# Attention and gated feed-forward on 8 cores: the first pair of heads and the first step in a written-out order, rotary angles summed by the matrix engine, and the last pair with its upper half first

## The chip, the cores and the metric

One Trainium2 chip, 8 cores. Every core runs the same program on its own batch row; no core talks to another. The metric is device time in microseconds (us) of the slowest core, median of the runs; a profiled execution has its own time and a span (first to last instruction) for every core.

## The reference, cut to what matters

For each batch row x (512 tokens, width 256):

```
x = x + layernorm(attention(layernorm(x)))
x = x + layernorm(ffn(layernorm(x)))
```

The attention has 16 heads of complex width 64. With `phase = cos(t*omega) + i sin(t*omega)`:

```
q, k, v = cproj(Wq), cproj(Wk), cproj(Wv)
qr, kr = q * phase, k * phase
E = exp(clip(-mu * |ti - tj|, -30, 0));  s = real(qr . conj(kr))
maha = max(|q|^2 + E*E*|k|^2 - 2*E*s, 0) / V          # V = a function of E*E
logits = coef * log1p(maha / nu) - 0.5 * 64 * log(V)   # causal
out = softmax(logits) @ v;  y = concat(real, imag) @ Wo
```

The feed-forward is `silu(x Wg) * (x Wu)`, times Wd, with integer weights scaled by 1/127. All arithmetic is float32; the projections split a float32 weight into a high and a low part.

## The kernel before, in words

There is no scheduler. Each engine's order is written out by hand, and semaphores tie the five queues together: TensorE (`pe`), VectorE (`dve`), ScalarE (`act`), GpSimd (`pool`) and SyncE (`sp`, which issues nearly all DMAs).

The 16 heads are worked in 8 steps of a pair (g = 0 to 7). Within a step a head (`hh` = 0 or 1) has four row tiles n = 0 to 3 of width 512, 384, 256 and 128, because of the causal mask. For each tile `scores` (PE, bank `ps`) is multiplied by a decay table (`decay`, DVE, L1361), combined with the key term (`distance`, DVE, L1370; its input `ek` is `decay_norm` of POOL, L489), then `log` (ACT, L1027), `logits` (DVE, L1376), `exp` (ACT, L1035), `turn` (PE transposes, L687), `keep_turned` (ACT, L1042), `attend` (PE, L698), `keep_y` (ACT) and `out_project` (PE, L710), and `add_output` (DVE, L1397) gathers the result. A pair's projections (`project`, L632), their squares (`square`, ACT, L1012) and their rotation (`rotate` on DVE, L1224, then `rotated` on POOL, L480) run one step ahead.

Weights come by DMA into `w_raw`, two buffers deep. `high_qk` and `high_v` (ACT, L323) make the high part, `low_qk` (DVE) and `low_v` (POOL, both L327) the low part. `high_qk(2)` converts the weights of pair 2, which `load_weights(2)` brings (L349 issues it).

Ahead of step 0 stands a prologue. The head parameters `hp` and frequencies `om` are loaded by two small DMAs of ACT's queue. From `hp` come decay vectors (`v_e`, `v_e2`, `v_t3`) on 80 partitions. SP writes them to memory (L388, L393) and reads them back as tables with a step of one element from partition to partition (`first_tables`, L358): first the E and E*E tables of pairs 0 and 1 (2 MB), then, after `v_t3`, their third table (1 MB). Only after those does SP issue `load_weights(2)`. Its order is the program order, and each of its DMAs uses one queue.

The rotary tables of pairs 0 and 1 (`ropes` 0 and 1) and of pairs 2 to 7 (ropes 2, 3, 4, stored to memory and loaded back) are made from angles: POOL makes the whole turns (`whole_turns`, L333 and L335), DVE takes three passes (`angles`, L340, L342, L344), ACT takes sines. In step 0 and the prologue PE has filler matmuls (`keep_busy`, L735).

The last pair has its own code behind the loop: `last_attend`, `last_project` (PE), `last_y` (ACT), `last_output` (DVE), and from there the upper half of the rows (tokens 256 to 511) is fed to the layer norms and the feed-forward first (`first_norm`, `residual`, `second_norm`, `f_transposes`, `gate_up`, `down`).

Of the kernel before, what the change touches and what calls it, by code (L numbers as in the profile page):

```python
# [19 lines left out]
Step = namedtuple("Step", "g par slot old nxt over")  # L20
# [3 lines left out]
H, DH = 16, 64  # L24
# [39 lines left out]
def build(nc, x_d, wqkv_d, wo_d, omega_d, par_d, wg_d, wu_d, wd_d, out_d):  # L64
    ctx = ExitStack()
    with ctx:
# [33 lines left out]
        ident = sb("ident", [P, P])  # L100
        heads = sb("heads", [P, HH, P])
# [68 lines left out]

        last_po = [[pa[1], po], [ps[1], pa[0]]]
# [26 lines left out]
        rot_dve = sem("rot_dve")  # L198
# [3 lines left out]
        sin_act = sem("sin_act")  # L202
# [74 lines left out]
        def steps():  # L277
            return [Step(g=g, par=g % 2, slot=g % 2, old=g > 0, nxt=g + 1 < G, over=g <= 1) for g in range(G)]
# [18 lines left out]
        def width(n):  # L297
            return (TILES[n] + 1) * P

# [36 lines left out]

        def angles(dve, k):
            z, rdy = ropes[k], ang_rdy[k]
            dve.wait_ge(rdy, 2)
            dve.scalar_tensor_tensor(z.ang, tokens, z.om, z.turns, ALU.mult, ALU.add).then_inc(rdy, 1)  # L340
            dve.wait_ge(rdy, 3)
            dve.scalar_tensor_tensor(z.ang, z.turns, REST / TURN, z.ang, ALU.mult, ALU.add).then_inc(rdy, 1)  # L342
            dve.wait_ge(rdy, 4)
            dve.tensor_scalar(z.ang, z.ang, 3.1415925, -3.1415925, ALU.min, ALU.max).then_inc(rdy, 1)  # L344

        @block.sync
        def _(sp):
# [12 lines left out]
            def store_rope(k):  # L360
                z = ropes[OWN + k]
                sp.wait_ge(sin_act, 3 * OWN + 4 * k + 4)
# [66 lines left out]
        def _(pool):  # L429


            credit(pool, (ek_pool, 8), (sum_pool, 2 + 1), (rot_pool[0], 4 + 2), (rot_pool[1], 4 + 2))
            pool.iota(tokens, pattern=[[1, N]], base=0, channel_multiplier=0,
# [15 lines left out]

            pool.wait_ge(om_in, 16)  # L450
# [60 lines left out]

            first_low_qk(0)
            first_real(0, 0)
            pool.wait_ge(sq_act, c0[4] + 4)
            pool.tensor_tensor(sq[:, 1, 0, :], sq[:, 1, 0, :], sq[:, 1, 1, :], ALU.add).then_inc(sum_pool, 1)
            pool.wait_ge(sum_pool, c0[2] + 2)
            first_real(1, 0)
            pool.wait_ge(first_tab[0][0], 32)
            decay_norm(c0, 0, 0, 0)
            first_low_qk(1)  # L520
            first_real(0, 1)
# [3 lines left out]
            low_v(0)  # L525
            decay_norm(c0, 0, 2, 0)
            for k in range(OWN + 1, OWN + ROPES - 1):
                whole_turns(pool, k)

            for it in steps():  # L530
# [55 lines left out]
        def _(pe):  # L586
# [3 lines left out]
            pe.wait_ge(consts, 10)  # L590
# [77 lines left out]
            def scores(c, g, hh, n):  # L668
                m, w = 4 * hh + n, width(n)
                if n == 0:  # L670
                    pe.wait_ge(rot_pool[hh], c[4] + 4)
                    if g == 0:
                        pe.wait_ge(rot_dve, 2 * hh + 2)
# [75 lines left out]
            scores(c0, 0, 0, 0)
            scores(c0, 0, 0, 1)  # L750
            pe.wait_ge(kn_act, c0[2] + 2)
            project(counts(1), 1, 0, 0)
            project(counts(1), 1, 0, 1)
            scores(c0, 0, 0, 2)
            keep_busy(2, pp[0])

            def last_attend(c, hh, n):
                i, m = n % 2, 4 * hh + n
                I = TILES[n]
                pe.wait_ge(pt_act, c[8] + m + 1)  # L760
                if hh and n == 0:
                    pe.wait_ge(x_dve, counts(G)[8])
                for j in range(I + 1):
                    last = mm(last_py[hh][:, I * P:(I + 1) * P], vt[:, (G - 1) % 2, j, hh * P:(hh + 1) * P], pt[:, i, j * P:(j + 1) * P],
# [60 lines left out]
            for it in steps():  # L825
# [3 lines left out]
                if it.old and it.nxt:  # L829
                    project(cn, g + 1, 0, 0)  # L830
                if it.old:
                    turn(cp, 0, 2)
                scores(c, g, 0, 3)
                if it.g == 0:
                    keep_busy(3, py)
                if it.old:
                    attend(cp, 0, 0, 1 - it.slot)
                scores(c, g, 1, 0)
                if it.g == 0:
                    keep_busy(3, py)  # L840
# [12 lines left out]
                scores(c, g, 1, 2)
                if it.g == 0:
                    keep_busy(3, py)
                if it.nxt:
                    project(cn, g + 1, 1, 0)
                if it.old:
                    turn(cp, 1, 1)
                scores(c, g, 1, 3)  # L860
                if it.old:
                    turn(cp, 1, 2)
                    attend(cp, 1, 0, 1 - it.slot)
                if it.nxt:
                    project(cn, g + 1, 1, 1)
                if it.old:
                    out_project(cp, g - 1, 0, 0)
                    attend(cp, 1, 1, 1 - it.slot)
                values(c, g, 0)
                if it.old:  # L870
                    turn(cp, 1, 3)
                    attend(cp, 1, 2, 1 - it.slot)
                    out_project(cp, g - 1, 0, 1)
                    attend(cp, 1, 3, 1 - it.slot)
                values(c, g, 1)
                if it.g == 0:
# [12 lines left out]
                if it.old:  # L889
                    out_project(cp, g - 1, 1, 1)  # L890
# [4 lines left out]
            turn(c, 0, 2)  # L895
# [4 lines left out]
            turn(c, 0, 3)  # L900
            turn(c, 1, 0)
            last_attend(c, 0, 2)
            last_attend(c, 0, 3)
            turn(c, 1, 1)
            last_attend(c, 1, 0)
            turn(c, 1, 2)
            last_attend(c, 1, 1)
            turn(c, 1, 3)
            last_project(c, 0, 1, 1)
            last_project(c, 1, 1, 3)  # L910
            last_attend(c, 1, 2)
            last_attend(c, 1, 3)
            last_project(c, 0, 0, 2)
            last_project(c, 1, 0, 4)
            keep_busy(6, py)
# [11 lines left out]
        def _(act):  # L927
# [8 lines left out]
            act.dma_start(om[:, :], omega_d).then_inc(om_in, 16)  # L936
# [25 lines left out]
            n_sin = [0]  # L962

            def sin_step(ins):
                n_sin[0] += 1
                ins.then_inc(sin_act, 1)

            def rope_sine(k):

                z = ropes[k]  # L970
                act.wait_ge(ang_rdy[k], 5)
                if k >= OWN:
                    sin_step(act.activation(z.sp, z.ang, ACT.Sin))
# [665 lines left out]
```

## Time and profile before

| | before |
|---|---|
| median of 3 runs (lowest, highest) | 289.23 us (288.69, 289.51) |
| profiled execution: its time | 289.52 us |
| profiled execution: span of the slowest core (core 2) | 287.7 us |
| spans of the 8 cores | 285.3 to 287.7 us |
| busy on core 2: PE, DVE, POOL, ACT | 264.6, 242.1, 207.9, 203.8 us |

The profiled time is 1.8 us longer than the span, and 0.29 us above the median. Busy times of PE include the filler matmuls, so its 92% is not a measure of work. Rows of a timeline give the start in us, the duration in us, the engine, the line, the operation and out<-in; a bracket at the end is the idle time of that engine just before it and what ended it. DMA rows give KB and the time from issue to landing.

### The profile page before, as it was taken

To read this page: it belongs to the slowest core of one execution; us is meant where nothing else is said; L and a number is where in the kernel's file an instruction comes from. 1 tells how busy PE (TensorE), PEld (TensorE's weight loads), DVE (VectorE), ACT (ScalarE), POOL (GpSimd) and SP (SyncE) were. 2 spreads that over 40 slices of the span, in tenths; PEclk is the share of its full clock that TensorE was granted. 3 is DMA by queue.
4 is the path that set the end of the run, shared out by engine and by line. 5 is a ranking of instruction groups with operands and counts; after the bars stand their busy time and mean duration, and the time that the engine had idled before them with its cause. 6 is when DMAs were issued, how large, how long until landed. Compare 5 with 4: busy or idle time off the path is not lost.

```text
span 287.7 us, 4924 instructions; the slowest of 8 cores (285.3 to 287.7 us)
## 1 busy us (share of the span) xinstructions
PE 264.6 (92%) x1462; PEld 201.9 (70%) x1462; DVE 242.1 (84%) x559; ACT 203.8 (71%) x435; POOL 207.9 (72%) x198
## 2 busy tenths in 40 slices
PE   5589889898999999999999999999999999998990
PEld 2256444564887779778877887796888698957980
DVE  0899999996999999999999899999999996295345
ACT  1873245899778968887897789688778989416541
POOL 5346989597988889898989999898997830013551
PEclk9999979997999999999999999999999999999996
DMA  5449579527951296269109984900730100000002
GB/s 131 162 49 120 144 68 81 202 88 276 240 183 69 43 217 233 96 131 241 69 7 220 278 266 118 190 23 2 147 111 0 36 2 1 2 1 0 2 0 75
DMA packets 13611, 31.13 MB, mean 108 GB/s; under 512 B 1184, under 2 KB 2448, under 8 KB 13584
## 3 DMA queue, kind: packets, MB, share of 16 engines
q1 hardware_dynamic: 12816, 28.44, 41.3%
q0 software_dynamic: 432, 2.36, 2.6%
q8 instruction: 12, 0.20, 0.3%
q14 instruction: 15, 0.12, 0.2%
q10 hardware_dynamic: 336, 0.01, 0.1%
HBM read 27.01 MB, written 3.79 MB: 107 GB/s over the span
## 4 chain that ended last, share of the span: by engine, by line
PE 39%; DVE 29%; POOL 12%; issue 10%; ACT 8%; DMA 1%; DVEq 0%; POOLq 0%; ACTq 0%
PE ps L675 7%; PE pa L632 7%; DVE rm L1224 6%; PE py L698 5%; PE po L710 5%; POOL ek L489 5%; DVE lg L1376 5%; PE pp L687 3%; PE pp L663 3%; POOL qk L480 2%; DVE acc L1397 1%; PE pa L651 1%; ACT lg L1027 1%; PE pa L810 1%; PE ps L810 1%
## 5 line engine op out<-in xcount | busy, mean ns | idle before, releaser
L480 POOL TENSOR_TENSOR qk<-rm 64x512 f32<-64x512 f32 x56 | 78.7, 1404 | 5.8 <-DVE rm L1224 2.3
L489 POOL TENSOR_TENSOR ek<-tabs,kn 128x512 f32<-128x512 f32 (+1 forms) x64 | 62.3, 982 | 17.1 <-DVE lg L1370 11.2
L1376 DVE CUSTOM_DVE_ANT_0 lg<-lg,tabs,nco 128x512 f32<-128x512 f32 (+1 forms) x64 | 55.1, 882 | 0.3 <-ACT lg L1027 0.3
L632 PE MATMUL pa<-xt,wt 128*128 128x512 f32 x168 | 48.2, 423 | 2.3 <-DVE rm L1224 2.1
L675 PE MATMUL ps<-qk 128*128 128x512 f32 (+3 forms) x128 | 47.6, 457 | 2.2 <-DVE lg L1370 2.1
L1027 ACT ACTIVATE lg<-lg,qb 128x512 f32<-128x512 f32 (+1 forms) x64 | 34.6, 559 | 8.4 <-DVE lg L1370 8.3
L698 PE MATMUL py<-pt,vt 128*128 128x128 f32 x280 | 40.4, 275 | 0.0
L698 PEld LDWEIGHTS py<-pt,vt 128*128 128x128 f32 x280 | 37.8, 191 | 3.6 <-issue 0.5
L632 PEld LDWEIGHTS pa<-xt,wt 128*128 128x128 f32 x168 | 30.6, 188 | 13.8 <-issue 8.2
L1370 DVE CUSTOM_DVE_ANT_0 lg<-ps,ek,qb 128x512 f32<-128x512 f32 (+1 forms) x64 | 35.2, 549 | 3.0 <-DVE ps L1361 1.1
L1224 DVE TENSOR_TENSOR rm<-pa,tabs 128x512 f32<-128x512 f32 x56 | 36.3, 677 | 0.1
L1042 ACT ACTIVATE pt<-pp 128x512 f32<-128x512 f32 (+1 forms) x64 | 27.6, 432 | 11.8 <-PE pp L687 10.3
L1361 DVE TENSOR_TENSOR ps<-ps,tabs 128x512 f32<-128x512 f32 (+1 forms) x64 | 31.4, 491 | 5.2 <-PE ps L675 5.0
L1035 ACT ACTIVATE pr<-lg,nmax 128x512 f32<-128x512 f32 (+1 forms) x64 | 35.4, 555 | 0.2
L735 PE MATMUL py<-tokens,ident 128*128 128x512 f32 x62 | 29.8, 622 | 3.5 <-POOL heads L447 3.5
L710 PE MATMUL po<-wot,yt 128*128 128x256 f32 x112 | 29.4, 384 | 1.3 <-DVE acc L1397 1.1
L687 PE MATMUL pp<-ident,pr 128*128 128x128 f32 x160 | 28.0, 275 | 0.2 <-ACT vt L1021 0.2
L675 PEld LDWEIGHTS ps<-qk 128*128 128x128 f32 x128 | 20.3, 196 | 9.5 <-DVE lg L1370 6.2
L710 PEld LDWEIGHTS po<-wot,yt 128*128 128x128 f32 x112 | 20.0, 190 | 9.8 <-issue 5.8
L663 PE MATMUL pp<-wt,xt 128*128 128x256 f32 x192 | 26.5, 288 | 0.0
L687 PEld LDWEIGHTS pp<-ident,pr 128*128 128x128 f32 x160 | 20.6, 143 | 7.9 <-issue 3.8
L1397 DVE SCALAR_TENSOR_TENSOR acc<-po,rden,acc 128x256 f32<-128x256 f32 x52 | 22.6, 474 | 3.8 <-PE po L710 3.3
(206 smaller groups left out, 434.9 us busy)
## 6 DMA issues: line engine op xcount, KB each, us to landing
tabs<-vec_d SPq DMA_DIRECT2D x6, 1536.0 KB, 11.9
w_raw<-wqkv SPq DMA_DIRECT2D x7, 768.0 KB, 12.6
tabs<-rope_d SPq DMA_DIRECT2D x6, 512.0 KB, 6.2
tabs<-vec_d SPq DMA_DIRECT2D x4, 512.0 KB, 13.2
wot<-wo SPq DMA_DIRECT2D x8, 256.0 KB, 5.2
rope_d<-rope_w SPq DMA_DIRECT2D x7, 256.0 KB
tabs<-vec_d SPq DMA_DIRECT2D x4, 256.0 KB, 12.0
w_raw<-wqkv SPq DMA_DIRECT2D x3, 256.0 KB, 7.8
```

Of the source, the lines that this page charges most:

```text
L480: pool.tensor_tensor(qk[part * DH:(part + 1) * DH, g % 2, z * HH + hh, :], rm[row, 2 * part, :], rm[row, 2 * part + 1, :], ALU.add if part ...
L489: pool.tensor_tensor(ek[:, n % 2, 0:w], tab(par, hh, E2_T, w), kn[:, hh, 0:w], ALU.mult).then_inc(ek_pool, 1)
L632: last = mm(pa[r][:, :], wproj(g, z, kt, a, r * P, (r + 1) * P), xt[:, kt, b, :], start=(n == 0), stop=(n == 3 * KT - 1))
L675: mm(ps[n % 2][:, 0:w], qk[:, g % 2, hh, TILES[n] * P:(TILES[n] + 1) * P], qk[:, g % 2, HH + hh, 0:w], start=True, stop=True).then_inc(s_r ...
L687: last = pe.transpose(pp[i][:, j * P:(j + 1) * P], pr[:, hh, o:o + P], ident[:, :])
L698: last = mm(py[:, I * P:(I + 1) * P], vt[:, slot, j, hh * P:(hh + 1) * P], pt[:, i, j * P:(j + 1) * P], start=(j == 0), stop=(j == I))
L710: last = mm(po[:, jj * D:(jj + 1) * D], yt[:, hh, j * P:(j + 1) * P], wot[:, g % 2, hh * D:(hh + 1) * D], start=True, stop=True)
L1027: act.activation(lg[:, hh, at(n)], lg[:, hh, at(n)], ACT.Ln, bias=qb[:, slot, 1, q:q + 1]).then_inc(ln_act, 1)
L1035: act.activation(pr[:, hh, at(n)], lg[:, hh, at(n)], ACT.Exp, bias=nmax[:, q:q + 1], scale=-1.0, accum_out=den[:, q:q + 1]).then_inc(ex_ac ...
L1224: tt(rm[:, m, :], pa[r][:, :], ropet(g % 2, m in (IS, RS)), ALU.mult).then_inc(mul_dve, 1)
L1370: dve._custom_dve(bass.dve_ops.TENSOR_ADD_SAT, out=lg[:, hh, at(n)], in0=ps[n % 2][:, 0:w], in1=ek[:, n % 2, 0:w], s0=3e38, s1=qb[:, slot, ...
L1376: dve.tensor_tensor_reduce(lg[:, hh, at(n)], lg[:, hh, at(n)], tab(g % 2, hh, T3_T, w), head_nco(g, hh, 0), 3e38, ALU.add, ALU.min, nmax[: ...
```

## The change

Four things are edited.

The angles. DVE's three passes are replaced. ACT makes the phases (`phases`: tokens times om, into `z.sp`), PE adds phase, whole turns and the remainder of the whole turns (a new tile `rest`, the identity times REST/TURN, made by POOL) in a PSUM bank with three float32 matmuls (`sum_angles`), and DVE's `angles` is one clamp that reads PSUM. The semaphores of sines, rotations and angles become one for each table or head.

The loads. The DMA of `om` moves from the head of ACT's queue to the head of POOL's; `hp` is now the first DMA of ACT's queue. SP's program is the same.

The prologue and step 0. Both are written out on all engines in a new order, and the loops over steps start at 1. `keep_busy` runs fewer times in them.

The last pair. Tiles 0 and 1 of both heads (rows 256 to 511) are turned, attended and projected before tiles 2 and 3 (`last_place` gives the place of a tile), and the filler before the feed-forward is 4 matmuls instead of 6.

```
@@ angles
+        def phases(act, k):
+            z = ropes[k]
+            act.wait_ge(om_in, 16)
+            act.activation(z.sp, tokens, ACT.Identity, scale=z.om).then_inc(phase_act[k], 1)
+
+        def sum_angles(pe, k):
+
+            z = ropes[k]
+            pe.wait_ge(phase_act[k], 1)
+            pe.wait_ge(ang_rdy[k], 2)
+            if k >= 3:
+                pe.wait_ge(ang_rdy[k - 2], 3)
+            dst = angle_bank[k][:, :]
+            pe.matmul(dst, ident[:, :], z.sp, start=True, stop=False)
+            pe.matmul(dst, ident[:, :], z.turns, start=False, stop=False)
+            pe.matmul(dst, rest[:, :], z.turns, start=False, stop=True).then_inc(ang_pe[k], 1)
+
         def angles(dve, k):
-            z, rdy = ropes[k], ang_rdy[k]
-            dve.wait_ge(rdy, 2)
-            dve.scalar_tensor_tensor(z.ang, tokens, z.om, z.turns, ALU.mult, ALU.add).then_inc(rdy, 1)
-            dve.wait_ge(rdy, 3)
-            dve.scalar_tensor_tensor(z.ang, z.turns, REST / TURN, z.ang, ALU.mult, ALU.add).then_inc(rdy, 1)
-            dve.wait_ge(rdy, 4)
-            dve.tensor_scalar(z.ang, z.ang, 3.1415925, -3.1415925, ALU.min, ALU.max).then_inc(rdy, 1)
+            z = ropes[k]
+            dve.wait_ge(ang_pe[k], 1)
+            dve.tensor_scalar(z.ang, angle_bank[k][:, :], 3.1415925, -3.1415925, ALU.min, ALU.max).then_inc(ang_rdy[k], 1)
...
@@ gpsimd, scalar: heads of the queues
+            pool.dma_start(om[:, :], omega_d).then_inc(om_in, 16)
...
-            act.dma_start(om[:, :], omega_d).then_inc(om_in, 16)
             act.dma_start(hp[:, 0:PAR], par_d[:, 0:PAR]).then_inc(p_load, 16)
...
+            act.wait_ge(consts, 10)
+            phases(act, 0)
             first_high(0)
...
@@ scalar: from the second pair's squares to the logarithms of step 1
+            square(c1, 0, 0)
+            square(c1, 0, 1)
+            log(c0, 0, 0, 0)
+            high_qk(2)
+            log(c0, 0, 1, 0)
+            log(c0, 0, 2, 0)
+            log(c0, 0, 3, 0)
+            rope_sines(3)
+            square(c1, 1, 0)
+            keep_values(c0, 0, 0)
+            square(c1, 1, 1)
+            exp(c0, 0, 0)
+            exp(c0, 0, 1)
+            log(c0, 1, 0, 0)
+            keep_turned(c0, 0, 0)
+            log(c0, 1, 1, 0)
+            log(c0, 1, 2, 0)
+            keep_values(c0, 0, 1)
+            log(c0, 1, 3, 0)
+            keep_norm_k(c1, 1, 0)
+            exp(c0, 0, 2)
+            exp(c0, 0, 3)
+            exp(c0, 1, 0)
+            exp(c0, 1, 1)
+            exp(c0, 1, 2)
+            exp(c0, 1, 3)
+            log(c1, 0, 0, 1)
+            keep_norm_k(c1, 1, 1)
+            log(c1, 0, 1, 1)
+            for it in steps()[1:]:
...
@@ vector: step 0, the part on both sides of the second logits
+            logits(c0, 0, 0, 0)
+            rotate(c1, 1, 0, IC)
+            decay(c0, 1, 0, 0)
+            logits(c0, 0, 0, 1)
+            distance(c0, 1, 0, 0)
+            rotate(c1, 1, 1, RC)
...
@@ tensor: the last pair
+        def last_place(hh, n):
+
+            return 4 * (n // 2) + 2 * hh + n % 2
...
+            last_turn(c, 0, 2)
+            last_attend(c, 1, 1)
+            last_project(c, 0, 1, 1)
+            last_turn(c, 0, 3)
+            last_project(c, 1, 1, 2)
...
-            keep_busy(6, py)
+            keep_busy(4, py)
```

Place 1: ScalarE between the squares of pair 1 (`sq<-pa`) and the first exponential (`pr,den<-lg`). Before, the sines of the stored tables come first, then one table load, all eight logarithms of step 0, the squares, and then the conversion `wt<-w_raw` of width 4x256, which is `high_qk(2)`:

```order
L983 ACTIVATE rope_w<-rope_w,half_pi 128x512
L1027 ACT_TABLE_LOAD
L1027 ACTIVATE lg<-lg,qb 128x512
L1027 ACTIVATE lg<-lg,qb 128x384
L1027 ACTIVATE lg<-lg,qb 128x256
L1027 ACTIVATE lg<-lg,qb 128x128
L1012 ACTIVATE sq<-pa 128x512 x2
L323 ACTIVATE wt<-w_raw 128x4x256
L1035 ACT_TABLE_LOAD
L1035 ACTIVATE pr,den<-lg,nmax 128x512
```

Now `high_qk(2)` (L331) stands behind the first logarithm:

```order
L1073 ACTIVATE sq<-pa 128x512 x2
L1088 ACT_TABLE_LOAD
L1088 ACTIVATE lg<-lg,qb 128x512
L331 ACTIVATE wt<-w_raw 128x4x256
L1088 ACTIVATE lg<-lg,qb 128x384
L1088 ACTIVATE lg<-lg,qb 128x256
L1088 ACTIVATE lg<-lg,qb 128x128
L1034 ACT_TABLE_LOAD
L1034 ACTIVATE rope_w<-rope_w 128x512
L1035 ACTIVATE xn<-rope_w 128x512
```

What moved: `high_qk(2)` went from behind eight logarithms to between the first and the second; it waits for the DMA of pair 2's weights (`w_in`), and every later row of ScalarE stands behind it.

Place 2: ScalarE at the start of the program. Before:

```order
L936 DMA om<-omega 128x6
L937 DMA hp<-params 80x7
L938 DMA hp<-params 80x16
L957 ACT_TABLE_LOAD
L957 ACTIVATE hp<-hp 80x5
```

Now:

```order
L1002 DMA hp<-params 80x7
L1003 DMA hp<-params 80x16
L1022 ACT_TABLE_LOAD
L1022 ACTIVATE hp<-hp 80x5
L1023 ACTIVATE hp<-hp 80x5
L1024 ACT_TABLE_LOAD
L1024 ACTIVATE hp<-hp 80x5
L348 ACTIVATE tabs<-tokens,om 128x512
L331 ACTIVATE wt<-w_raw 128x2x256
```

What moved: `om` left this queue, so the DMA of `hp` is its first; the phases of the first table stand ahead of the first weight conversion.

Place 3: TensorE in the last pair, from behind `out_project` to the fillers. L687 and L840 are transposes (`turn`), L764 and L850 `last_attend`, L778 and L864 `last_project`. Before:

```order
L687 MATMUL pp<-ident,pr 128x128 x2
L764 MATMUL py<-pt,vt 128x128 x7
L687 MATMUL pp<-ident,pr 128x128 x5
L764 MATMUL py<-pt,vt 128x128 x3
L687 MATMUL pp<-ident,pr 128x128 x3
L764 MATMUL ps<-pt,vt 128x128 x4
L687 MATMUL pp<-ident,pr 128x128 x2
L764 MATMUL ps<-pt,vt 128x128 x3
L687 MATMUL pp<-ident,pr 128x128
L778 MATMUL po<-wot,yt 128x256 x2
L778 MATMUL pa<-wot,yt 128x256 x2
L764 MATMUL ps<-pt,vt 128x128 x3
```

Now:

```order
L840 MATMUL pp<-ident,pr 128x128 x4
L850 MATMUL py<-pt,vt 128x128 x7
L840 MATMUL pp<-ident,pr 128x128 x3
L850 MATMUL ps<-pt,vt 128x128 x4
L840 MATMUL pp<-ident,pr 128x128 x2
L850 MATMUL ps<-pt,vt 128x128 x3
L864 MATMUL po<-wot,yt 128x256 x2
L840 MATMUL pp<-ident,pr 128x128
L864 MATMUL pa<-wot,yt 128x256 x2
L840 MATMUL pp<-ident,pr 128x128 x2
L850 MATMUL ps<-pt,vt 128x128 x3
```

What moved: 4 transposes and 3 attend products now stand behind the first projection instead of ahead of it; the two projections of the lower half still come at the very end.

## Rows read from the trace of the kernel before

**Rows 1.** The cores: span, mean granted TensorE clock.
```profile
core 2: 287.7 us, clock 0.980
...
core 7: 285.3 us, clock 0.990
```

**Rows 2.** Core 2: length, busy of PE, PEld, DVE, ACT, POOL; PEclk, DMA, GB/s.
```profile
30.00:45.00 15.00, 13.07 (x36) 6.80 (x35) 14.22 (x20) 5.33 (x10) 13.87 (x13) 0.89 0.66 93
```

**Rows 3.** Core 2, timeline of DVE: two of the three passes of `angles(1)`.
```profile
30.39 1.65 DVE L340 SCALAR_TENSOR_TENSOR vt<-tokens,om,vt 128x512 f32<-128x512 f32 x1
...
33.77 1.40 DVE L344 TENSOR_SCALAR vt<-vt 128x512 f32<-128x512 f32 x1
```

**Rows 4.** Core 2, timeline of the prologue.
```profile
7.37 0.28 DVE L1250 TENSOR_SCALAR vec<-vec,hp 80x128 f32<-80x128 f32 x1 [7.37 <-DMA hp<-params]
...
9.29 0.63 ACT L323 ACTIVATE wt<-w_raw 128x512 fp32r<-128x512 f32 x1
9.94 1.28 ACT L994 ACT_TABLE_LOAD   x1
11.23 0.31 ACT L994 ACTIVATE vec<-vec 80x128 f32<-80x128 f32 x1
14.17 1.28 SPq L388 DMA_DIRECT2D vec_d<-vec  x2
```

**Rows 5.** Core 7, timeline of the prologue.
```profile
12.38 1.26 SPq L388 DMA_DIRECT2D vec_d<-vec  x2
```

**Rows 6.** Core 2, timeline of ACT and DVE in step 0.
```profile
52.47 0.63 ACT L973 ACTIVATE rope_w<-rope_w 128x512 f32<-128x512 f32 x1 [1.09 <-DVE rope_w L344]
54.91 1.28 ACT L1027 ACT_TABLE_LOAD   x1
56.21 3.73 ACT L1027 ACTIVATE lg<-lg,qb 128x512 f32<-128x512 f32 x8
59.85 1.06 ACT L1012 ACTIVATE sq<-pa 128x512 f32<-128x512 f32 x2
60.80 1.05 ACT L323 ACTIVATE wt<-w_raw 128x1024 fp32r<-128x1024 f32 x1
...
77.53 0.68 DVE L1224 TENSOR_TENSOR rm<-pa,tabs 128x512 f32<-128x512 f32 x1
```

**Rows 7.** Core 2, timeline: DMA issues.
```profile
1.28 0.40 ACTq L936 DMA_DIRECT2D om<-omega  x1
1.74 1.43 SPq L384 DMA_DIRECT2D w_raw<-wqkv  x3
39.22 0.33 SPq L349 DMA_DIRECT2D w_raw<-wqkv  x1
64.85 0.37 SPq L349 DMA_DIRECT2D w_raw<-wqkv  x1
```

**Rows 8.** Core 2, DMA issues at 1.28, 1.74, 39.22, 64.85: KB, us to landing.
```profile
om<-omega ACTq DMA_DIRECT2D x1, 3.0 KB, 3.0
w_raw<-wqkv SPq DMA_DIRECT2D x1, 256.0 KB, 7.2
w_raw<-wqkv SPq DMA_DIRECT2D x1, 768.0 KB, 14.4
w_raw<-wqkv SPq DMA_DIRECT2D x1, 768.0 KB, 6.1
```

**Rows 9.** Core 7, the same for `load_weights(2)`.
```profile
37.47 0.33 SPq L349 DMA_DIRECT2D w_raw<-wqkv  x1
...
w_raw<-wqkv SPq DMA_DIRECT2D x1, 768.0 KB, 10.8
```

**Rows 10.** Groups of ACT: count, busy us, mean ns.
```profile
L1035 ACT ACTIVATE pr<-lg,nmax 128x512 f32<-128x512 f32 (+1 forms) x64 | 35.4, 555 | 0.2
```

**Rows 11.** Core 2, timeline of the last pair.
```profile
253.58 0.87 DVE L1497 SCALAR_TENSOR_TENSOR acc<-pa,rden,acc 128x256 f32<-128x256 f32 x2
...
251.85 1.03 PE L778 MATMUL pa<-wot,yt 128*128 128x256 f32 x4
```

More of the change, by code:

```diff
@@ L277, in steps @@
         def steps():
-            return [Step(g=g, par=g % 2, slot=g % 2, old=g > 0, nxt=g + 1 < G, over=g <= 1) for g in range(G)]
+            return [Step(g=g, par=g % 2, slot=g % 2, nxt=g + 1 < G, over=g <= 1) for g in range(G)]
         def tab(par, hh, k, w):
@@ L1066, in _ @@
                 g = it.g
[L1067 removed]
+                if g + 2 < G:
                     high_qk(g + 2)
[L1069 to L1070 removed]
+                keep_turned(cp, 0, 1)
                 if it.nxt:
@@ L1349, in _ @@
-            angles(dve, 1)
+            c1 = counts(1)
             def bounds(c, g, slot, bank):
@@ new lines, in _ @@
+            dve.wait_ge(p_act, 6)
+            step(stt(v_t3, v_lnv, col(RL), v_t3, ALU.mult, ALU.subtract))
+            settle()
+            step(ts(v_t3, v_t3, col(RB), None, ALU.add))
+            assert done[0] == V_TABLES, done
+            first_imaginary(1, 0)
+            angles(dve, 1)
+            step(tt(col(NCO + 1), col(SP + 4), col(C1), ALU.mult))
+            settle()
+            step(stt(col(NCO + 2), col(SP + 4), col(C2), col(NCO + 1), ALU.mult, ALU.add))
+            settle()
@@ L1415, in _ @@
+            rotate(c1, 1, 0, RC)
             decay(c0, 0, 2, 0)
             distance(c0, 0, 2, 0)
-            angles(dve, OWN)
-            for it in steps():
+            rotate(c1, 1, 0, IS)
+            decay(c0, 0, 3, 0)
+            rotate(c1, 1, 0, RS)
+            angles(dve, 3)
+            distance(c0, 0, 3, 0)
+            dve.wait_ge(first_tab[0][1], 32)
+            logits(c0, 0, 0, 0)
+            rotate(c1, 1, 0, IC)
+            decay(c0, 1, 0, 0)
+            logits(c0, 0, 0, 1)
@@ new lines, in _ @@
+            distance(c0, 1, 0, 0)
+            rotate(c1, 1, 1, RC)
+            logits(c0, 0, 0, 2)
+            decay(c0, 1, 1, 0)
+            rotate(c1, 1, 1, IS)
+            logits(c0, 0, 0, 3)
+            rotate(c1, 1, 1, RS)
+            distance(c0, 1, 1, 0)
+            low_qk(2, 0)
+            decay(c0, 1, 2, 0)
+            rotate(c1, 1, 1, IC)
+            decay(c0, 1, 3, 0)
+            distance(c0, 1, 2, 0)
+            distance(c0, 1, 3, 0)
+            logits(c0, 0, 1, 0)
+            logits(c0, 0, 1, 1)
@@ L1420, in _ @@
+            logits(c0, 0, 1, 2)
+            dve.wait_ge(first_tab[1][0], 32)
+            decay(c1, 0, 0, 1)
+            bounds(c1, 1, 1, pa[0])
+            logits(c0, 0, 1, 3)
+            distance(c1, 0, 0, 1)
+            decay(c1, 0, 1, 1)
+            inverse(c0, 0)
+            decay(c1, 0, 2, 1)
+            distance(c1, 0, 1, 1)
+            distance(c1, 0, 2, 1)
+            low_qk(2, 1)
+            for it in steps()[1:]:
                 c = counts(it.g)
```

491 lines of the change are left out of this document (251 added, 240 removed).

## The prediction

> **What bounds the kernel now.** I read four views, in this order. The spans of the cores come first: they lie between 285.3 and 287.7 us [rows 1]. Then the busy time by stretch: between 30 and 45 us DVE is busy for 14.22 of 15 us and ACT for 5.33 [rows 2], so in the prologue and step 0 DVE is the full engine and ACT waits for it. The timeline says with what: one pass of `angles(1)` takes 1.65 us, and the three of them last from 30.39 to 35.17 [rows 3]. Last, the chain of releases at the start. On core 2 DVE and ACT can't begin before `hp` lands, and DVE begins at 7.37 [rows 4]; the write of the decay vectors is issued at 14.17 there, and at 12.38 on core 7 [rows 4, 5]. That is 1.8 us apart, and the spans of these two cores differ by 2.4 us [rows 1]. So an early difference is not absorbed by the 7 steps behind it; I let a shift that is left at the start of step 1 count in full.
>
> **The change part by part.**
>
> The angles. DVE loses ten long passes (two for each of five tables) and keeps five clamps. A pass costs 1.65 us in [rows 3]; that is the dear end, since POOL is at work for 13.87 of those 15 us [rows 2]. A clamp was 1.40 us there. A clamp that reads PSUM has no row; I bound it from 0.68 (the PSUM read of `rotate` [rows 6]) to 1.40. At the dear end DVE is relieved of 16.5 us of work. ACT gets five phases, each at most the 0.63 of a sine of the same shape [rows 6], 3.2 us in all. PE gets 15 float32 matmuls in place of fillers. I cost all of this at nothing on the path, and the reason is the next part: what hides it is a wait on ACT which begins later than all of it ends. If that cover were gone, the relief would show (first rival).
>
> The new wait. `high_qk(2)` now follows the first logarithm of step 0. Its weights come through SP's queue behind the 3 MB of tables. In the trace of before they are issued at 39.22 [rows 7] and land 14.4 us later [rows 8], at 53.6, though the same 768 KB take 6.1 us when the queue is short, for the issue at 64.85 [rows 7, 8]. No one waited for them: they were used at 60.80 [rows 6]. In the new order their issue can be up to 4 us earlier, since the low weights it waits for are done sooner, but the tables ahead of them in the queue aren't, so I count the landing from the tables. Call it W. ACT should reach `high_qk(2)` near 40 us: by the old order it needs four conversions, eight squares and keeps, three sets of sines and seven table loads, which is 4 x 0.63 + 8 x 0.55 + 3 x 2.4 + 7 x 1.28 = 23 us [rows 4, 6], from about 5 on; the other 12 us up to 40 are for its waits on DVE and PE, a guess, but it may be as much as 20. So ACT stands still for some 11 us. Behind it stand the other seven logarithms, the last sines, all exponentials. DVE stops at its second `logits`, with `distance` and the rotation of pair 1's keys queued behind; PE stops at the first `turn`, which waits for an exponential.
>
> When W comes. `hp` is now first in its queue. `om` had that place: issued at 1.28 [rows 7], landed 3.0 us later [rows 8], at 4.3. I take that for `hp`, against 7.37 before [rows 4]. Then the first weight conversion is the next bound: its 256 KB, issued at 1.74 [rows 7], land 7.2 us later [rows 8], at 8.94 (9.29 before [rows 4]). From there, with durations of [rows 4]: 0.63 conversion, 1.28 table load, 0.31 exponential, gives 11.2; DVE then needs one pass like that of L1250 (0.28) and a second of the same shape (0.28): the vectors are written at 11.8 instead of 14.17, 2.4 us earlier. Before, the second pass stood against POOL's weight conversion; now it comes between two of them. From the write to W it took 53.6 - 14.17 = 39.4 us on core 2, and on core 7 (37.47 + 10.8) - 12.38 = 35.9 us [rows 5, 9]. So W lies between 47.7 and 51.2; the slowest core counts, and I take 50.8.
>
> From W to step 1. ACT then runs without a gap up to the square of pair 2's first projection, which lets DVE start `rotate` at 77.53 [rows 6]. The sum: two `high_qk` 2.1 and one `high_v` 0.5 (from 1.05 for a double one); nine logarithms 4.3 (eight take 3.73, the largest are in the majority); five table loads 6.4; one set of sines 2.4 (52.47 to 54.91); three squares and two `keep_values` 2.5 (a pair of squares 1.06 less overlap), two `keep_norm_k` and two `keep_turned` 2.0 at the same size [rows 6]; eight exponentials 4.4 [rows 10]. That is 24.6. I add 0.7 for two waits that I see in it (the third logarithm of head 1 for `distance`, `keep_norm_k` for PE, which has just stood still) and 0.3 for hops. `rotate` starts at W + 25.6 = 76.4, against 77.53: **-1.1 us**. With W = 47.7 it is -4.2, with W = 51.2 it is -0.7.
>
> The table loads. The new order has five behind W, where the old one has three from its first logarithm on. A load takes 1.28 us, and the first logarithm starts 0.02 us after it [rows 6]. The Trainium skill, ScalarE: Activation LUTs, section What ACT_TABLE_LOAD costs, puts a drain of about 1.38 us on top of each switch. The trace has no such time behind the load; by the page the stretch would be 6.9 us longer.
>
> The last pair. Ahead of the first `last_project` go 4 transposes and 3 products, which at 0.11 to 0.2 us each (four records of a projection, of twice the width, take 1.03, 0.26 each [rows 11]) is 0.8 to 1.4 us. But the lower half's projections are not earlier: the same PE work is ahead of them, and they start at 251.85 and right after. DVE adds the first of them at 253.58 [rows 11], 0.7 us after it is there (251.85 + 1.03 = 252.9). Only this 0.7 can be won before the residual. I take **-0.6**; bounds 0 and -1.4. The two fillers left out cost nothing unless PE then waits long enough to lose its clock; the 4 transposes behind them at double their length would be 0.4 to 0.8 more, and I leave that out of the sum.
>
> The sum is -1.7. Against the profiled 289.52 this is 287.8; that execution stands 0.3 above the median, so the median goes from 289.23 to **287.5**. A measurement of this kernel can tell about 0.3% (0.9 us) from no change.
>
> **The rivals.**
>
> First: no wait that counts. The weights land early, because they are issued up to 4 us sooner and the queue drains faster than in core 2's trace. For it: 6.1 us is enough when the queue is short [rows 8]. Against: DMA is busy at 0.66 in [rows 2] and the tables must go first. The limit is then DVE's relief, or the weights of pair 3, which before came at 64.85 + 6.1 = 71 [rows 7, 8] and are wanted 1.2 us ahead of `rotate`'s square. With W at 47.7 the gain is 4.2 + 0.6 = 4.8 us, median 284.4. Chance 0.17.
>
> Second, on the other side: `hp` doesn't land earlier in effect, or its gain is lost before the write (the DMA of `om`, now made by POOL, delays POOL's constants and the power of the layer norm; ACT's new phase waits for `om`). Then the vectors are written near 14.2, W is 53.6 as before, and `rotate` starts at 79.2: +1.7, less 0.6, is +1.1, median 290.3. It decides from W = 52.5 on, where the last pair's gain is used up. For it: `om` now goes a way that the trace doesn't show for a small load. Against: both must be ready only by 8.9, a spare of 4 us. Chance 0.21.
>
> Third: a table switch also waits for the engine to run empty. If that took as long as the load itself, the five behind W would cost 5 x 1.28 = 6.4 us more, median 293.9; against it stands the 0.02 us between a load and the next logarithm [rows 6]. Chance 0.02. The drain that the page named above gives is about the same size.
>
> Fourth: the change moves nothing, as the stall eats exactly what the start gives (W near 52). Median 289. Chance 0.15.
>
> My case has 0.45.
>
> **How the numbers follow.** My case alone: W from 49.7 to 51.7 gives 286.4 to 288.4. The range for 8 in 10 goes from the first rival to the second: 284.4 to 290.5. Faster by over 0.3% (under 288.4): my case 0.43 and the first rival, 0.60. Slower (over 290.1): the second rival but for 0.03, and the third, 0.20. Within: the fourth, 0.03 of the second and 0.02 of mine, 0.20.
>
> **What would show it.** Right: `high_qk(2)` on ACT has an idle time of about 10 us ahead of it, ended by the DMA of `w_raw`; PE has a gap of about that length near 50 to 60 us, and comes out of it with a lower granted clock than the 0.980 of the whole [rows 1]; `hp` lands near 4.3; the vector write is issued near 11.8; from the end of the wait to `rotate` of pair 2 it is 25 to 26 us; the steps from there on are as long as before; the first `last_output` starts 1 us or more ahead of its old distance to the last exponential, but the residual only 0.6. Wrong: a short or no wait at `high_qk(2)` (first rival), a write at 14 us (second), or a `rotate` that is late by another engine though ACT was in time.

## The result and the profile after

| | before | after |
|---|---|---|
| median | 289.23 us | 292.71 us (292.08 to 294.5) |
| ratio to before, 95% interval | 1 | 1.0131 (1.0089 to 1.0174) |
| the same pair again, beside experiments | 289.15 us | 291.26 us, ratio 1.0086 (1.006 to 1.0111) |
| spans of the cores | 285.3 to 287.7 us [rows 1] | 286.9 to 290.9 us |

The changed kernel is slower by 0.9 to 1.3%; forecast were 287.5 us and a range up to 290.5. The slowest core of the profiled run is core 5. In a few runs the cores of one or both dies show a lower granted clock and take some 5% or more longer; the ratios leave these runs out, while the medians of the experiments still hold them.

The cores after (span, mean granted TensorE clock), beside [rows 1]:

```profile
core 2: 289.3 us, clock 0.966
...
core 5: 290.9 us, clock 0.967
```

The wait that the prediction spoke of is there. ScalarE on core 5, in step 0, answers to [rows 6]:

```profile
43.73 0.73 ACT L1088 ACTIVATE lg<-lg,qb 128x512 f32<-128x512 f32 x1
56.38 1.06 ACT L331 ACTIVATE wt<-w_raw 128x1024 fp32r<-128x1024 f32 x1 [11.92 <-issue]
57.34 1.29 ACT L1088 ACTIVATE lg<-lg,qb 128x384 f32<-128x384 f32 x3
```

ScalarE stands still for 11.92 us between the first logarithm and `high_qk(2)`. The bracket says "issue" because the profile found no releaser; that it is the DMA follows from the issue (38.76) and its landing time (17.5 us), which make 56.3. The two views, SyncE's timeline and the DMA issues of that stretch, answer to [rows 7] and [rows 8]:

```profile
15.87 1.27 SPq L409 DMA_DIRECT2D vec_d<-vec  x2
...
38.76 2.13 SPq L370 DMA_DIRECT2D w_raw<-wqkv  x1
```

```profile
w_raw<-wqkv SPq DMA_DIRECT2D x1, 768.0 KB, 17.5
```

TensorE stops behind it (its timeline, core 5) and comes back at the lower clock (by stretch: length, busy of PE, PEld, DVE, ACT, POOL; PEclk, DMA, GB/s):

```profile
66.01 1.12 PE L735 MATMUL pp<-ident,pr 128*128 128x128 f32 x4 [12.29 <-ACT pr L1096]
```

```profile
57.00:65.00 8.00, 0.00 (x0) 0.00 (x0) 3.40 (x9) 7.92 (x13) 3.02 (x3) 0.50 0.26 102
65.00:82.00 17.00, 15.66 (x67) 10.21 (x68) 13.58 (x34) 16.50 (x35) 11.69 (x12) 0.85 0.63 211
```

The granted clock is 0.50 (the 1.2 GHz level) in the stretch in which TensorE is idle, and 0.85 on average behind it; from 40.00 to 53.70, with TensorE busy throughout, it had been 1.00. ScalarE is busy for 16.50 of the 17 us, so it sets the pace there and TensorE's clock does not.

What came later than forecast is the write of the decay vectors, 15.87 instead of 11.8. Core 5, timelines of ScalarE, GpSimd and VectorE, to be read beside [rows 4]:

```profile
4.08 0.21 ACT L1022 ACTIVATE hp<-hp 80x5 f32<-80x5 f32 x1 [0.64 <-DMA hp<-params]
...
8.89 0.72 ACT L348 ACTIVATE tabs<-tokens,om 128x512 f32<-128x512 f32 x1 [2.85 <-DMA om<-omega]
```

```profile
8.86 0.25 POOL L474 TENSOR_SCALAR om<-om 128x5 f32<-128x5 f32 x1 [3.35 <-DMA om<-omega]
...
10.67 1.04 POOL L478 TENSOR_TENSOR rstd<-rstd,mhalf 128x4 f32<-128x4 f32 x1
```

```profile
7.06 0.17 DVE L1358 TENSOR_SCALAR rstd<-mv 128x4 f32<-128x4 f32 x1
...
11.75 1.38 DVE L1332 TENSOR_SCALAR xn<-xin,mv,rstd 128x256 f32<-128x256 f32 x4 [3.43 <-POOL rstd L478]
13.59 0.69 DVE L365 TENSOR_SCALAR yt<-py 128x512 f32<-128x512 f32 x1 [0.46 <-PE py L360]
14.20 0.43 DVE L1378 TENSOR_TENSOR vec<-vec 80x128 f32<-80x128 f32 x1
14.66 1.18 DVE L1380 TENSOR_SCALAR vec<-vec 80x128 f32<-80x128 f32 x1
```

`hp` did land early (4.08). `om`, issued by GpSimd, landed at 8.8; its issue at 1.57 took 7.2 us to land. GpSimd's power for the layer norm (L478), whose input VectorE had ready at 7.2 (L1358), stands behind `om` and two whole-turn passes in its queue, VectorE's normalization of x behind that, and the two passes that finish the vectors behind the normalization and behind the clamp of the first angles (L365), which waits for TensorE's three-term sum.

The end of the last pair on core 2, VectorE, beside [rows 11] (the order of the adds is the same; each core's time here also holds the late start):

```profile
255.45 0.88 DVE L1611 SCALAR_TENSOR_TENSOR acc<-pa,rden,acc 128x256 f32<-128x256 f32 x2 [0.81 <-PE pa L864]
```

### The profile page after: what moved, and what is told of

Same layout as the page of the kernel before. It is cut to its first block, busy times and chain, and to the rows that moved or that the text cites. A ratio compares the mean times of both kernels' runs of the same rounds, so it can differ in the third digit from the quotient of the medians.

```text
span 290.9 us, 4895 instructions; the slowest of 8 cores (286.9 to 290.9 us)
## 1 busy us (share of the span) xinstructions
PE 254.2 (87%) x1442; PEld 197.7 (68%) x1442; DVE 231.1 (79%) x549; ACT 212.2 (73%) x444; POOL 205.2 (71%) x200
## 4 chain that ended last, share of the span: by engine, by line
PE 36%; DVE 24%; issue 13%; POOL 10%; ACT 8%; DMA 6%; SPq 1%; DVEq 0%; POOLq 0%; ACTq 0%
DVE rm L1311 6%; PE ps L723 5%; POOL ek L508 5%; PE po L758 5%; DVE lg L1412 5%; PE py L746 4%; PE pa L680 4%; PE pp L711 3%; PE pp L735 3%; DMA om<-omega 2%; POOL qk L499 2%; DMA vec_d<-vec 2%; DVE acc L1433 1%; PE pa L896 1%; PE ps L896 1%
## 5 line engine op out<-in xcount | busy, mean ns | idle before, releaser
L499 POOL TENSOR_TENSOR qk<-rm 64x512 f32<-64x512 f32 x56 | 77.9, 1392 | 5.9 <-DVE rm L1311 2.4
L508 POOL TENSOR_TENSOR ek<-tabs,kn 128x512 f32<-128x512 f32 (+1 forms) x64 | 61.2, 964 | 25.0 <-DVE lg L1406 17.4
L1412 DVE CUSTOM_DVE_ANT_0 lg<-lg,tabs,nco 128x512 f32<-128x512 f32 (+1 forms) x64 | 53.0, 848 | 9.6 <-ACT lg L1088 8.8
L723 PE MATMUL ps<-qk 128*128 128x512 f32 (+3 forms) x128 | 46.6, 451 | 0.6 <-DVE lg L1406 0.5
L746 PE MATMUL py<-pt,vt 128*128 128x128 f32 x280 | 40.6, 276 | 0.0
L735 PE MATMUL pp<-ident,pr 128*128 128x128 f32 x147 | 25.9, 277 | 12.3 <-ACT pr L1096 12.3
L1096 ACT ACTIVATE pr<-lg,nmax 128x512 f32<-128x512 f32 (+1 forms) x64 | 35.5, 557 | 0.1
L735 PEld LDWEIGHTS pp<-ident,pr 128*128 128x128 f32 x147 | 18.9, 143 | 19.5 <-ACT pr L1096 13.1
L1103 ACT ACTIVATE pt<-pp 128x512 f32<-128x512 f32 (+3 forms) x57 | 24.8, 436 | 9.6 <-PE pp L735 9.2
L711 PEld LDWEIGHTS pp<-wt,xt 128*128 128x128 f32 x192 | 24.1, 191 | 0.6 <-issue 0.5
L622 POOL TENSOR_TENSOR f_rstd<-f_rstd,mhalf 128x2 f32<-128x2 f32 x6 | 4.3, 719 | 28.5 <-DVE f_rstd L1627 28.4
```

Of the source, the lines that this page charges most:

```text
L499: pool.tensor_tensor(qk[part * DH:(part + 1) * DH, g % 2, z * HH + hh, :], rm[row, 2 * part, :], rm[row, 2 * part + 1, :], ALU.add if part ...
L508: pool.tensor_tensor(ek[:, n % 2, 0:w], tab(par, hh, E2_T, w), kn[:, hh, 0:w], ALU.mult).then_inc(ek_pool, 1)
L711: last = mm(pp[half][:, jj * W2:(jj + 1) * W2], xt[:, kt, a, j * P:(j + 1) * P], wproj(g, 2, kt, b, 0, W2), start=(n == 0), stop=(n == 3 * ...
L723: mm(ps[n % 2][:, 0:w], qk[:, g % 2, hh, TILES[n] * P:(TILES[n] + 1) * P], qk[:, g % 2, HH + hh, 0:w], start=True, stop=True).then_inc(s_r ...
L735: last = pe.transpose(pp[i][:, j * P:(j + 1) * P], pr[:, hh, o:o + P], ident[:, :])
L746: last = mm(py[:, I * P:(I + 1) * P], vt[:, slot, j, hh * P:(hh + 1) * P], pt[:, i, j * P:(j + 1) * P], start=(j == 0), stop=(j == I))
```

## The experiments

The theory: the time after is the landing of pair 2's weights, W, plus a fixed stretch, and W hangs on the write of the vectors and on what lies ahead of the weights in SyncE's queue. The rivals: VectorE, GpSimd or the tables set the start of step 1 anyway; the place of `om` alone is what went wrong. The experiments ran on three chips (e1 to e4; e0, e5, e6, e8; e7, e9, e10), so each is read by its ratio to the kernel before that ran beside it. The conversion of pair 2's weights, `high_qk(2)`, starts at W wherever ScalarE waits for them.

**e0_after_again.** The changed kernel itself. 

> The changed kernel, unchanged, beside the next three on the same chip, to compare them with: 292.7 us, within 0.8 us.

Measured: 291.26 us (290.44 to 293.08), 1.4 us under the forecast and outside its 0.8 us. W is 53.0 to 56.0 on the 8 cores, and `rotate` of pair 2 starts 25.2 to 26.4 us behind it.

**e1_weights_later.**

```
             log(c0, 0, 0, 0)
-            high_qk(2)
...
             exp(c0, 0, 1)
+            high_qk(2)
             log(c0, 1, 0, 0)
```

> The changed kernel with one edit: ScalarE converts the weights of pair 2 (high_qk(2)) behind the second exponential of step 0 instead of behind its first logarithm. Theory (the wait for these weights sets the start of step 1, which follows the end of the wait by 25.6 us): about 12 us of the work now behind the wait goes ahead of it, so rotate of pair 2 starts 6 to 9 us earlier (72 to 76 us on most cores) and the time is 284 to 287 us. Rival (VectorE, GpSimd or the third decay table, which lands at 46.5 us, set the start of step 1 anyway): less than 2 us is gained, 291 us or more.

Measured: 289.56 us, ratio 1.0002 (0.9983 to 1.002). Neither number was met, and the reason is a second wait. The cores part in two groups. Cores 0, 3, 5 and 6 have spans of 279.0 to 281.3 us and start `rotate` at 70.1 to 72.5; the other four have 285.9 to 288.1 and start it at 76.0 to 77.2. ScalarE at `high_qk(3)`, core 4, then core 6:

```profile
74.67 1.06 ACT L331 ACTIVATE wt<-w_raw 128x1024 fp32r<-128x1024 f32 x1 [6.31 <-issue]
```

```profile
67.55 1.06 ACT L331 ACTIVATE wt<-w_raw 128x1024 fp32r<-128x1024 f32 x1
```

And SyncE on core 4:

```profile
51.31 3.35 SPq L389 DMA_DIRECT2D rope_d<-xn  x1
65.67 0.34 SPq L392 DMA_DIRECT2D tabs<-rope_d  x1
66.10 0.37 SPq L370 DMA_DIRECT2D w_raw<-wqkv  x1
```

SyncE issues nothing between 54.7 and 65.7: by its program it waits until the stored tables have landed, and pair 3's weights (66.10) are behind that wait. With the first wait gone, ScalarE catches up with this one.

**e2_om_back.**

```
-            pool.dma_start(om[:, :], omega_d).then_inc(om_in, 16)
...
+            act.dma_start(om[:, :], omega_d).then_inc(om_in, 16)
             act.dma_start(hp[:, 0:PAR], par_d[:, 0:PAR]).then_inc(p_load, 16)
```

> The changed kernel with one edit: the DMA of om goes back to the head of ScalarE's queue, ahead of hp. Theory (the late landing of om, through GpSimd's whole turns and its power for the layer norm, holds back VectorE's decay vectors and so every DMA behind them): om lands near 4.3, hp near 6 to 7 us, the vectors are written 0.5 to 1.5 us earlier on the slowest core, and the time falls by about as much, 291.2 to 292.2 us. Rival (the place of the vectors in VectorE's queue alone makes them late, or what om gains hp loses): no change, 292.7 within 0.4 us.

Measured: 291.13 us, ratio 1.0071 (1.0055 to 1.0088); the changed kernel again has 1.0086 (1.006 to 1.0111). The difference is inside both intervals, so this doesn't show that `om` costs anything. The writes lie between 13.67 and 16.64, on the latest cores no earlier than with `om` on GpSimd, so the forecast for the slowest core was missed. W lies between 48.8 and 55.0, on most cores earlier than in e0. The edit is not a clean test of `om`: what `om` gains `hp` loses, which ScalarE now uses on core 4 from 6.87 us on instead of 4.43, and on four cores (0, 4, 5, 6) the sum on TensorE that the clamp waits for is slow (last section).

**e3_before_om_pool.** The kernel before with that one DMA moved to the head of GpSimd's queue.

> The kernel before with one edit: the DMA of om is issued at the head of GpSimd's queue. Theory: hp lands 2 us earlier, om 3 to 4 us later; GpSimd's power for the layer norm comes behind om, so the vectors are written no earlier than before, and nobody waits for the weights of pair 2 in this kernel: 289.2 within 0.8 us. Rival (hp first shortens the whole start): 287.2 us.

Measured: 289.21 us, ratio 1.0008 (0.9991 to 1.0026). In the kernel before, the move of `om` alone is neither gain nor loss. As nobody waits for pair 2's weights there, this says nothing about what `om` costs where ScalarE waits for them.

**e4_sp_order.**

```
             first_tables(0, 0, 2)
-            first_tables(1, 0, 2)
             sp.wait_ge(p_dve, V_TABLES)
             sp.dma_start(vec_rows(2), v_t3).then_inc(vec_out[1], 16)
             sp.wait_ge(vec_out[1], 16)
             first_tables(0, 2, 3)
+            sp.wait_ge(wqk_lo, 2)
+            sp.wait_ge(wv_lo, 1)
+            load_weights(2)
+            first_tables(1, 0, 2)
             first_tables(1, 2, 3)
```

The loop behind it no longer issues `load_weights(2)`.

> The changed kernel with one edit in SyncE's order: the tables of pair 0, then their third table, then the weights of pair 2, and only then the tables of pair 1. Theory (the wait for the weights sets the start of step 1): 1.5 MB less lies ahead of the weights, they land near 44 to 47 us, ScalarE waits for them at most 2 us, and the time is 283 to 286 us. Rival (VectorE, GpSimd or the rate of the DMA engines sets the start of step 1 once the wait is gone): 288 us or more.

Measured: ratio 0.985 (0.9796 to 0.9904), median 284.75 us. The weights land at 41.1 to 43.6, earlier than the forecast 44 to 47. ScalarE starts `high_qk(2)` at 42.2 to 46.5 and waits at most 0.21 us for it. So the wait was the whole loss and more. On core 0 and core 7 it then waits 2.57 and 3.39 us at `high_qk(3)`, and core 7 has the longest span, 281.8 us.

**e5_vectors_first.** The two passes that finish the vectors go ahead of the first clamp:

```
-            angles(dve, 0)
             dve.wait_ge(p_act, 4)
             step(tt(v_e2, v_e, v_e, ALU.mult))
             settle()
             step(ts(v_e, v_e, -2.0, None, ALU.mult))
             assert done[0] == V_E, done
+            angles(dve, 0)
```

> The changed kernel with one edit in VectorE's order: the two passes that finish the decay vectors stand ahead of the clamp of the first angles, which waits for TensorE, instead of behind it. Theory (in the changed kernel the write of the vectors comes 4.1 to 5.1 us after the normalization of x, 2.84 us in the kernel before, and the weights of pair 2 land a fixed time after it): the write moves 1 to 1.9 us earlier on every core, and the time falls by 1 to 2 us against the changed kernel beside it. Rival (the landing of the weights hangs on the DMA engines' load, not on the write): less than 0.5 us.

Measured: 290.1 us, ratio 1.0034 (1.0019 to 1.005) beside 1.0086 (1.006 to 1.0111) for the changed kernel, 1.2 us less. The writes come at 12.35 to 14.04 instead of 14.67 to 16.88, and W at 50.5 to 54.2 instead of 53.0 to 56.0, both about 2 us earlier. The write moves W, and W the time. Core 5, VectorE and SyncE (the changed kernel had 14.20, 14.66 and 15.87):

```profile
11.55 0.28 DVE L1377 TENSOR_TENSOR vec<-vec 80x128 f32<-80x128 f32 x1
11.87 1.20 DVE L1379 TENSOR_SCALAR vec<-vec 80x128 f32<-80x128 f32 x1
```

```profile
13.09 1.27 SPq L409 DMA_DIRECT2D vec_d<-vec  x2
```

**e6_old_last.** The changed kernel with `last_turn`, `last_attend` and `last_turned`, their order and 6 fillers as before.

> The changed kernel with the last pair as in the kernel before (order, fillers). Theory (the new order of the last pair is worth what the profiles show from rotate of pair 2 to the end, 210.2 us before and 209.1 after on core 2): 1.1 us slower than the changed kernel beside it, the third add of the last pair 0.8 us later. Rival (the last pair gives nothing, the middle steps do): within 0.3 us of it.

Measured: 292.9 us, ratio 1.0127 (1.0108 to 1.0145) against 1.0086. The ratio has the scatter of the start in it; the better measure is one core from `rotate` of pair 2 to the third add of the last pair. Core 4, this kernel (`rotate` at 81.89), then e0 beside it (79.13):

```profile
257.74 0.87 DVE L1597 SCALAR_TENSOR_TENSOR acc<-pa,rden,acc 128x256 f32<-128x256 f32 x2
```

```profile
254.28 0.87 DVE L1611 SCALAR_TENSOR_TENSOR acc<-pa,rden,acc 128x256 f32<-128x256 f32 x2 [0.82 <-PE pa L864]
```

That is 175.85 us and 175.15, so the add is 0.7 us earlier in the new order, and the residual behind it (258.74 and 255.13) 0.85. From `rotate` to the end of the span it is 209.7 to 209.8 us on the 8 cores here and 208.9 to 209.1 in e0, about 0.8 apart.

**e8_before_sp.** The kernel before with SyncE's order of e4.

> The kernel before with SyncE's new order (tables of pair 0, their third table, the weights of pair 2, the tables of pair 1). Theory (in the kernel before no one waits for these weights, VectorE's passes over the angles set the end of the start): the weights land 6 us earlier or more, and the time is 289.2 within 0.8 us. Rival (the DMA queue set the pace before too): 286 us or less.

Measured: 289.12 us, ratio 0.9996 (0.9987 to 1.0006). The weights are issued as late as before (37.6 to 39.1) but land at 41.8 to 44.5, where they landed at 48.3 to 53.6. Core 2, for the issue at 37.85, to be read beside the 14.4 us of [rows 8]:

```profile
w_raw<-wqkv SPq DMA_DIRECT2D x1, 768.0 KB, 4.4
```

The order that takes the changed kernel from a ratio of 1.0086 to 0.985 is worth nothing in the one before.

**e9_weights_later_both** and **e10_sp_both** add to e1 and e4:

```
                 if t == 0:
                     store_rope(0)
+                    sp.wait_ge(wqk_lo, 4)
+                    sp.wait_ge(wv_lo, 2)
+                    load_weights(3)
                     sp.wait_ge(rope_out[0], 64)
```

> The changed kernel with high_qk(2) behind the second exponential, as in e1_weights_later, and the DMA of pair 3's weights issued behind the stores of the first stored tables instead of behind their landing and the load of pair 2's tables. Theory (in e1 the gain of the removed wait was taken by the next wait on four or five cores, 3.4 to 6.3 us at high_qk(3), since SyncE issues these weights at 65.5 to 66.1 us there and at 62 to 64.4 on the cores that did not wait): no core waits there, all spans are 279 to 283 us, the time 282 to 285 us. Rival (those cores are late by their own start, and the wait only shows it): 287 us or more.

Measured: 284.06 us, ratio 0.9839 (0.9818 to 0.986); no core waits at `high_qk(3)`. The second wait is what hid the gain of e1. (SyncE's loop no longer issues `load_weights(3)` in either kernel.)

> e4_sp_order with pair 3's weights issued early in the same way. Theory: the cores that waited at high_qk(3) in e4 (core 0 for 2.6, core 7 for 3.4 us) wait no more, the slowest span falls from 281.8 to about 280, the time from 284.8 to about 283 us. Rival: ScalarE's own work from high_qk(2) to high_qk(3), 22.4 us without a gap, sets the pace, and the time stays at 284.8 within 0.5 us.

Measured: 281.87 us, ratio 0.9759 (0.9736 to 0.9782), no wait at either conversion on any core. The forecast was about 283.

**e7_all.** e10 with e5's edit and `om` at the head of ScalarE's queue.

> e10_sp_both with the two edits of the start added: om back at the head of ScalarE's queue, and the decay vectors ahead of the first clamp. Theory (an earlier write of the vectors still moves all that hangs on the tables): 1 us less than e10_sp_both, near 282 us. Rival (with the tables no longer waited for, the start is set by the layer norm and the projections): equal to e10_sp_both within 0.5 us.

Measured: 279.53 us, ratio 0.9678 (0.9656 to 0.9701), 3.2% under the kernel before and 2.3 us under e10, where 1 us was forecast. The two added edits are not separated here. The writes come at 11.68 to 12.89, `high_qk(2)` at 40.6 to 42.7, `rotate` 24.9 to 25.0 us behind it. Its cores lie between these two:

```profile
core 4: 276.7 us, clock 0.988
...
core 6: 274.9 us, clock 0.988
```

By stretch on core 3 (columns as in [rows 2]), and below it the same stretches of the kernel before on core 2:

```profile
15.00:40.00 25.00, 22.69 (x81) 14.02 (x82) 20.82 (x41) 18.61 (x30) 19.10 (x19) 0.93 0.71 142
40.00:65.00 25.00, 23.16 (x109) 15.16 (x107) 22.80 (x50) 24.79 (x46) 21.62 (x20) 1.00 0.61 180
```

```profile
15.00:40.00 25.00, 22.31 (x82) 13.40 (x81) 24.01 (x45) 12.62 (x21) 17.66 (x17) 0.95 0.68 101
40.00:65.00 25.00, 23.91 (x84) 13.18 (x82) 24.13 (x41) 17.22 (x32) 20.25 (x18) 0.98 0.63 115
```

VectorE was busy for 24.01 and 24.13 of 25 us and is now for 20.82 and 22.80; ScalarE, at 24.79 of 25 us from 40 on, has taken its place as the full engine. The same 25 us hold different parts of the program in the two kernels.

## Why the prediction was wrong, by its steps

**What bounds the kernel before.** The weights of pair 2 do not: taking their landing forward by 7 us on average in that kernel moves nothing (e8). That VectorE sets the start there agrees with its busy time of 14.22 of 15 us [rows 2]; no run relieves VectorE alone.

**The angles, costed at nothing behind the new wait.** Right for what the relief of VectorE gives, which the wait hides. Wrong for the first angles: they stand ahead of the decay vectors. The clamp and the wait for TensorE's sum delay the vectors (e5), and the first phase, which waits for `om`, stands ahead of ScalarE's first conversion. Once the wait is gone, the changed kernel is well under the one before (e10 against e8, which has the same order of the tables and of pair 2's weights). That difference also holds the new order of the prologue and step 0, pair 3's earlier weights and the last pair; no run has the new order with the old angles, so the share of the angles is not shown.

**The new wait.** Right in kind, with TensorE's pause behind it: 11.92 us on core 5, 7.3 to 10.3 on the other cores, forecast about 11. That the length fits so well is luck. ScalarE reached `high_qk(2)` at 44.46 on core 5 (42.6 to 45.8 on the 8 cores) instead of near 40, and W came 5.6 us late, so two misses cancel. The prediction had called the 12 us for ScalarE's waits up to there a guess.

**When W comes. This is the step that failed**, at the words "DVE then needs one pass like that of L1250 (0.28) and a second of the same shape (0.28): the vectors are written at 11.8". It counted those passes from ScalarE's exponential and left out what stands ahead of them in VectorE's own queue: the normalization of x and the clamp of the first angles. The write came at 15.87 on core 5, 4.1 us after the forecast, in three parts. The exponential ended at 11.76 instead of 11.2 (0.6 us), as the first phase stands ahead of it and waited for `om` until 8.89. The passes began at 14.20 (2.4 us later): the normalization, held by GpSimd's power and so by `om`, began at 11.75, and the clamp, held by TensorE's sum, at 13.59. The two passes then took 1.67 us up to the write instead of 0.56 (1.1 us): the second takes 1.18 and runs beside GpSimd's weight conversion (13.21 to 15.76), not between two of them as the prediction had it.

The queue order was open to reading: the rule that every instruction ahead in the queue counts was applied to SyncE and ScalarE and not to VectorE. The timeline of the kernel before (core 2, VectorE) shows the passes right behind the normalization, 1.1 us after the exponential had ended (11.54):

```profile
11.33 1.38 DVE L1245 TENSOR_SCALAR xn<-xin,mv,rstd 128x256 f32<-128x256 f32 x4 [0.52 <-POOL rstd L455]
12.63 0.28 DVE L1290 TENSOR_TENSOR vec<-vec 80x128 f32<-80x128 f32 x1
12.95 1.20 DVE L1292 TENSOR_SCALAR vec<-vec 80x128 f32<-80x128 f32 x1
```

e5 shows that this step moves the result: it takes the clamp away from in front of the passes and gets 2 us of W and 1.2 us of time. Its writes, at 12.35 to 14.04, are still later than 11.8, since the normalization stays in front.

**From the write to W.** Mis-sized: forecast 35.9 to 39.4 us with 39.0 taken, measured 37.5 to 40.5, 40.5 on the slowest core (in the kernel before 35.5 to 39.4 on the 8 cores). This is 1.5 us. That the stores of the first stored tables now begin 2 us earlier (44.52 here, 46.50 on core 2 before) and may delay the weights is a possible reason; no run separates it.

**From W to `rotate`.** Right: forecast 25.6, measured 56.38 to 81.98, which is 25.60, on core 5, and 25.5 to 26.4 on the 8 cores. The five table loads are in it at 1.28 us each, with nothing on top. With the drain that the Trainium skill, ScalarE: Activation LUTs, section What ACT_TABLE_LOAD costs, adds to each switch, 6.9 us more would be in that stretch; the trace doesn't agree.

**The last pair.** Right, -0.6 forecast, -0.7 to -0.85 measured (e6). The steps ahead of it were to be as long as before: from `rotate` to the end it took 210.1 to 210.2 us before and 208.9 to 209.1 now, so another 0.4 us is gained somewhere in them, and no run says where. As forecast, the lower half's add still waits for TensorE (0.81 us of idle time).

**The sum.** 4.1 us of the write and 1.5 us of the interval are 5.6 us. From `rotate` to the end it took 208.9 us instead of the forecast 209.6 (210.2 less 0.6), which takes 0.6 off and leaves 5.0. The prediction had 287.8 for a profiled execution, which gives 292.8 against 292.71 measured.

**The second rival** was near. It had the late write and one of its causes, GpSimd's power behind `om`, and lacked the clamp; it put the write at 14.2 and the time at 290.3, and the cores have 14.3 to 15.9. How much of the loss is `om` stays open in part. Its early return alone gave no gain clear of the noise (e2), and e3 can't show one. But with the clamp out of the way the writes come at 11.68 to 12.89 with `om` on ScalarE's queue (e7) and at 12.35 to 14.04 with it on GpSimd's (e5). So both count: the order of VectorE's queue, shown by e5, and `om`, seen in the traces and not priced by itself.

## What to carry to other kernels

A wait that ScalarE or VectorE newly makes for a transfer costs what the transfer is late, and the transfer is late by everything ahead of it in its queue and by everything ahead of its trigger in the queue of the engine that triggers it; walk both queues row by row. When a wait is removed and the time hardly moves, look per core for the next wait behind it before calling the wait harmless. A change can free the engine that was full and still lose: here the changed kernel with SyncE's transfers issued in another order (e10) is 2.4% faster than before instead of about 1% slower. And when a forecast length is met, look at both of its ends: the wait here had the right length with each end some 5 us late.

## What the runs showed of the hardware

The same three-term sum in float32 on TensorE took about twice as long on some cores, at a granted clock of 1.00 in both. Core 4 of e2_om_back, then core 2:

```profile
9.64 2.08 PE L358 MATMUL py<-tabs,ident 128*128 128x512 f32 x2 [1.67 <-ACT tabs L348]
11.51 1.91 PE L359 MATMUL py<-yt,ident 128*128 128x512 f32 x2
13.22 1.07 PE L360 MATMUL py<-yt,rest 128*128 128x512 f32 x2
```

```profile
8.25 1.12 PE L358 MATMUL py<-tabs,ident 128*128 128x512 f32 x2 [0.35 <-ACT tabs L348]
9.21 1.02 PE L359 MATMUL py<-yt,ident 128*128 128x512 f32 x2
10.07 1.02 PE L360 MATMUL py<-yt,rest 128*128 128x512 f32 x2
```

TensorE had been idle for 1.67 us ahead of it instead of 0.35, but core 7 of the same run, with 1.80 us of idle time, was as fast as core 2 (1.12 and 1.02), and core 3 of the changed kernel took 2.05 us for the first pair with no idle time ahead of it. On core 5 of e2 the second pair took 1.92 us, and there the granted clock is 0.50 (1.2 GHz) from 11.50 to 13.20. So the slow pairs have the length of those at the lower level, while the clock record of core 4 stays at 1.00 throughout; which of the two is right on core 4 stays open. Where it happens, it puts the clamp, and in this order the decay vectors, up to 1.8 us back.

The same 3 KB load, `om`, as the first DMA of its queue, landed 2.6 to 3.4 us after its issue from ScalarE (before and e2, all cores) and 5.0 to 7.6 us after its issue from GpSimd (after, e0 and e3, all cores). The prediction had counted on a spare of 4 us here.
